# A merged attention stage: where the query and value projections stand beside the attended products, and the order of the drain

## The diff under test

Steps of the loop, on TensorE and in the matching order on ScalarE: in the even step the queries of the next group now come between scores and attended products; in the odd step two of the four value products do, and the other two stay behind. In the drain, `output(SG - 1)` comes ahead of `finish(SG - 2)`, with the waits on the shared PSUM tiles turned accordingly: the output waits for ScalarE's copies of y, the finish for the residual of the last group, the last base for VectorE's copies of the transposed y. VectorE's `choices` is split in two, `logits` (which empties the PSUM tiles) and `ranked` (the top 2), so that the residual of the last group goes ahead of `logits(SG - 2)`, and `ranked(SG - 2)` behind `hidden(SG - 1)`.

```diff
 # ScalarE
-            def values(it):
-                for i in range(NV):
+            def values(it, part=range(NV)):
+                for i in part:
...
                 for i in late_of(n):
                     late_heads(i)
+                if it + 1 < SG:
+                    if g == 0:
+                        queries(it + 1)
+                    else:
+                        values(it + 1, range(NV // 2))
                 if n >= 1:
                     numerators(n - 1)
                 if g == 0 and it + 1 < SG:
-                    queries(it + 1)
                     keys(it + 1)
...
                 if g == NG - 1 and it + 1 < SG:
-                    values(it + 1)
+                    values(it + 1, range(NV // 2, NV))
 # VectorE
-                        choices(it - 2)
+                        logits(it - 2)
+                        ranked(it - 2)
             residual(SG - 2)
             denominators(N - 1)
             reciprocals(N - 1)
             hidden(SG - 2)
-            choices(SG - 2)
             residual(SG - 1)
+            logits(SG - 2)
             x_tails(SG - 1)
             hidden(SG - 1)
-            choices(SG - 1)
+            ranked(SG - 2)
+            logits(SG - 1)
+            ranked(SG - 1)
 # TensorE, output(it)
+                    elif it < SG - 1:
+                        pe.wait_ge(yn_ok, (it - 1) * 2 + e + 1)
                     else:
-                        pe.wait_ge(yn_ok, (it - 1) * 2 + e + 1)
+                        pe.wait_ge(y_ok, it * C - e)
 # TensorE, base(cb), free(b)
+                    elif cb < SG - 1:
+                        pe.wait_ge(x2_ok, (cb + 1) * C - b)
                     else:
-                        pe.wait_ge(x2_ok, (cb + 1) * C - b)
+                        pe.wait_ge(yn_ok, cb * 2 - b)
 # TensorE, finish(cb)
                 pe.wait_ge(y_ok, cb * C + C)
+                if cb == SG - 2:
+                    pe.wait_ge(x2_ok, SG * C)
 # TensorE, the loop
                 scores(n)
+                if it + 1 < SG:
+                    if g == 0:
+                        queries(it + 1)
+                    else:
+                        values(it + 1, range(NV // 2))
                 if n >= 1:
                     attend(n - 1)
                 if g == 0:
                     if it + 1 < SG:
-                        queries(it + 1)
                         keys(it + 1)
...
                 else:
                     if it + 1 < SG:
-                        values(it + 1)
+                        values(it + 1, range(NV // 2, NV))
...
             attend(N - 1)
             base(SG - 2)
+            output(SG - 1)
             finish(SG - 2)
-            output(SG - 1)
             base(SG - 1)
             finish(SG - 1)
```

More of the change, by code:

```diff
@@ L875, in hidden, with logits @@
                 dve.tensor_tensor(ha_lo[:, :], ha, ha_hi[:, :].bitcast(F32), ALU.subtract).then_inc(ha_lo_ok, 1)
-            def choices(cb):
-                tiles = slice(cb * U, (cb + 1) * U)
+            def logits(cb):
                 dve.wait_ge(lm_ok, cb + 1)
@@ L888, in choices, with ranked @@
                                     ps_a[1 - i][:, :].rearrange("p (u d) -> p u d", u=2)).then_inc(yn_ok, 1)
+            def ranked(cb):
+                tiles = slice(cb * U, (cb + 1) * U)
                 dve.wait_ge(route, cb * (R + 1) + 1)
```

## What the kernel has to compute

```python
x = x + attn(cond(x, cond_8, ...), in_proj_weight, in_proj_bias, out_w, out_b)
x = x + ffn(cond2(x, cond_8, W_base, b_base, As, Bs), ...)

def attn(query, ...):            # L = 8 (batch axis), 256 sequences, 16 heads of 16
    q, k, v = split(query @ in_proj_weight.T + in_proj_bias)
    q, k = relu(q), relu(k)      # each also scaled by sin(theta) and cos(theta)
    kv = einsum('bshd,bshm->bhmd', k_, v)
    z = 1 / maximum(einsum('blhd,bhd->blh', q_, k_.sum(axis=1)), 1e-3)
    return einsum('blhd,bhmd,blh->blhm', q_, kv, z) @ out_w.T + out_b

def cond2(x, w, ...):            # a base product plus a low-rank one
    return x @ W_base.T + b_base + 2 * lora(x, As, Bs, w)

def ffn(x, ...):                 # a shared GEGLU MLP, and 12 experts, top 2 by logits
    logits = (x @ Wr + br) / 1.5
    ...
```

## Where the time went without the edit

| | |
|---|---|
| median of 3 runs | 1047.57 us |
| profiled execution | 1046.13 us |
| its span | 1043.3 us |
| mean granted TensorE clock | 0.975 of full |
| TensorE busy, share of the span | 973.3 us, 93% |
| VectorE, ScalarE, GpSimd busy | 66%, 58%, 32% |
| merged stage in the trace | about 436 to 580 us |

### Profiler output for the unedited kernel

One profiled execution on the slowest core, in us unless ns is written; L12 is line 12 of the kernel. 1 busy time (PEld: TensorE's weight loads), 2 busy tenths in 40 slices (PEclk: granted clock), 3 DMA queues, 4 the chain that ended last, 5 costly groups with the idle time before them and its releaser, 6 DMA issues. The chain is left out here.

```text
span 1043.3 us, 25874 instructions
## 1 busy us (share of the span) xinstructions
PE 973.3 (93%) x9414; PEld 936.3 (90%) x9414; DVE 693.3 (66%) x1220; ACT 609.0 (58%) x1207; POOL 329.0 (32%) x306
## 2 busy tenths in 40 slices
PE   6999999999999999788888899399999999999995
PEld 5999999999999999776766788299999999999995
DVE  5757475747575757546565533278888888888883
ACT  5646364646464646545322233188888888888882
POOL 0052000000000000055432462046666666666664
PEclk9999999999999999999988899789999999999998
DMA  7679151515171513302010233487777777777742
GB/s 257 208 219 324 51 192 62 193 62 192 62 259 66 182 62 122 82 15 73 16 37 35 82 129 94 127 314 228 235 233 231 233 231 231 232 231 232 231 131 30
DMA packets 58282, 162.29 MB, mean 156 GB/s; under 512 B 14593, under 2 KB 32770, under 8 KB 58082
## 3 DMA queue, kind: packets, MB, share of 16 engines
q1 hardware_dynamic: 45298, 138.98, 37.9%
q0 software_dynamic: 12912, 22.25, 9.9%
HBM read 138.31 MB, written 22.89 MB: 155 GB/s over the span
## 5 line engine op out<-in xcount | busy, mean ns | idle before, releaser
L1516 POOL TENSOR_TENSOR e_w_lo<-e_w_raw,e_w_hi 128x512 fp32r<-128x512 f32 x81 | 120.1, 1483 | 136.3 <-DVE e_w_lo L1612 126.4
L1556 ACT ACTIVATE e_w_hi<-e_w_raw 128x512 fp32r<-128x512 f32 x243 | 143.3, 623 | 4.1 <-DMA e_w_raw<-in_ffn_w 4.1
L670 POOL TENSOR_TENSOR b_v_pad<-attn_raw,rows_sb 128x128 f32<-128x128 f32 x32 | 13.5, 457 | 368.2 <-ACT attn_raw L749 368.2
L368 DVE TENSOR_TENSOR a_w_lo<-a_w_raw,a_w_hi 128x512 fp32r<-128x512 f32 x204 | 128.3, 685 | 1.4 <-ACT a_w_hi L287 1.4
L381 DVE SCALAR_TENSOR_TENSOR a_hid<-a_ps_u,a_w_col,a_g_act 128x512 f32<-128x512 f32 x96 | 72.1, 751 | 79.9 <-ACT a_g_act L303 79.8
L441 PE MATMUL a_ps_g<-a_x_hi,a_w_hi 128*128 128x256 f32 x384 | 109.7, 286 | 12.3 <-DVE a_x_lo L373 9.3
L303 ACT ACTIVATE a_g_act<-a_ps_g 128x512 f32<-128x512 f32 x96 | 57.3, 597 | 108.3 <-PE a_ps_u L443 108.3
L287 ACT ACTIVATE a_w_hi<-a_w_raw 128x512 fp32r<-128x512 f32 x204 | 112.6, 615 | 3.2 <-DMA a_w_raw<-in_cond_w 3.2
L384 DVE TENSOR_TENSOR a_h_lo<-a_hid,a_h_hi 128x512 fp32r<-128x512 f32 x96 | 66.5, 692 | 70.5 <-ACT a_h_hi L308 70.5
L460 PE MATMUL a_ps_d<-a_h_hi,a_w_hi 128*128 128x256 f32 x384 | 108.9, 284 | 2.1 <-DVE a_h_lo L384 2.1
L441 PE MATMUL a_ps_u<-a_x_hi,a_w_hi 128*128 128x256 f32 x384 | 109.2, 284 | 0.0
(11 more groups left out here) (212 smaller groups left out, 3152.8 us busy)
## 6 DMA issues: line engine op xcount, KB each, us to landing
e_w_raw<-in_ffn_w SPq DMA_DIRECT2D x81, 768.0 KB, 6.9
a_w_raw<-in_cond_w SPq DMA_DIRECT2D x68, 768.0 KB, 4.2
x_slots<-a_slots POOLq DMA_DIRECT2D x27, 258.0 KB, 5.6
e_x_raw<-x_slots SPq DMA_DIRECT2D x27, 258.0 KB, 2.8
e_b<-in_be POOLq DMA_DIRECT2D x27, 128.0 KB, 3.7
a_x_raw<-in_xT SPq DMA_DIRECT2D x8, 256.0 KB, 4.7
b_x<-in_xT SPq DMA_DIRECT2D x8, 256.0 KB, 4.2
x2d<-b_x SPq DMA_DIRECT2D x4, 512.0 KB, 3.6
```

The lines of the kernel that those rows point to most:

```text
L368: dve.tensor_tensor(w_lo[:, slot, cols], w_raw[raw][:, cols], w_hi[:, slot, cols].bitcast(F32), ALU.subtract).then_inc(w_lo_ok, 1)
L1516: pool.tensor_tensor(w_lo[:, slot, cols], w_raw[slot][:, cols], w_hi[:, slot, cols].bitcast(F32), ALU.subtract).then_inc(wd_lo_ok, 1)
L1556: act.activation(w_hi[:, slot, cols], w_raw[slot][:, cols], ACT.Copy).then_inc(w_hi_ok, 1)
```

## A guess before measuring

The prediction took the merged attention stage as bound by TensorE's own order of work plus its holes. From 1047.57 us it took 2.8 for holes and 0.5 for the drain: 1044.3 us, range 1040.0 to 1048.0.

## Timing with the edit

About level: a run takes 0.35% less time than it did.

The changed kernel takes 1043.85 us (median of 9 runs, 1041.63 to 1045.18) against 1046.98 us for the kernel before in the same rounds; the ratio is 0.9965, 95% interval [0.9954, 0.9975], that is about 3.7 us less. The profiled execution took 1043.16 us, its span is 1041.4 us (before 1046.13 and 1043.3), and the mean granted TensorE clock is 0.975 in both.

The account below looks back on a forecast made before the run.

Parts of the forecast that it names:

- the holes are instruction fetches, at fixed places in the stream: Attended products of the merged stage: holes 255 to 256 matmuls apart, read as TensorE running out of fetched instructions; 7.5 us.
- the split closes only the hole of step 3: Steps 1 to 5: twelve wide matmuls split the tiny-matmul run; only step 3's stretch takes them in, 1.3 us surely gained.
- a calmer fetch: Merged stage, steps 1 to 5: the fetch gets a calmer start, about 1.5 us more gained.
- the rule that a hole stays where a stretch of 128 matmuls lies wholly within the 192 tiny ones: Steps 1, 2 and 5: a stretch of 128 still lies wholly within the 192 attended matmuls, unlike step 3.
- the new drain gains 0.5 us: Drain: the 1.53 us hole hides behind the finish; waits for residual and copies of y give most back; 0.5 us gained.
- The sum: Whole kernel: 1047.57 less 2.8 for holes and 0.5 for the drain, 1044.3 us.
- The hole term: Attended products, steps 1 to 5: 2.8 us of 6.4 us of holes go, 1.3 surely and about 1.5 more.
- the drain term: Drain, from finish to last base: 0.5 us gained after new waits give back most of the hidden 1.53 us hole.
- The way to the other side: Merged stage and drain: holes stay whole, new waits add some 2 us, 1049.5 us; no chance of its own given.

## Looking back

### Why the prediction was right, and where two of its terms were off

The main cause: the new order takes holes out of TensorE's stream in which it had no instructions to run. With the new order of the steps alone, and the old drain, the kernel took 1043.70 us against 1047.57 us, ratio 0.9964 [0.9947, 0.9981]; the whole change gave 0.9965 [0.9954, 0.9975]. In the profiles the holes (idle time of TensorE in the merged stage in which it waited for nothing that the profile shows) fell from 8.5 us to 4.7 us, and 3.7 us of time went.

- **That the holes are instruction fetches, at fixed places in the stream: right.** Each hole of the stage in the traces before and after ends 1.2 to 1.6 us after the end of a 16384-byte instruction packet, and there is one packet for each 128 or so matmuls. (The distance of 255 to 256 matmuls is by the trace's count, in which a float32 matmul of the source is two.) With 64 matmuls of no use put ahead of the stage, the holes of steps 1, 2 and 5 of the kernel before moved from behind the 169th, 144th and 160th attended matmul to behind the 105th, 80th and 96th, the sum of the holes rose from 8.5 to 12.9 us, and the kernel became 0.49% slower [0.33%, 0.66%], although those 64 took only 1.20 us in a stretch in which TensorE waited 2.9 us anyhow. A part of that time is a lower clock (a mean of 0.970 against 0.973). A shift of 128 left the pattern of the changed kernel as it was.
- **That the split closes only the hole of step 3, with 1.5 us more from a calmer fetch, 2.8 us in all: under-sized.** In steps 1 to 3 and 5 holes of 6.4 us became 2.9 us, so 3.5 us went. Step 3 lost its 1.62 us and steps 1 and 5 kept a hole (1.82 and 1.09 us), as forecast. The step that failed was the rule that a hole stays where a stretch of 128 matmuls lies wholly within the 192 tiny ones of the attended products. In step 2 it still does, from behind the 4th to behind the 132nd, and yet the hole of 1.38 us is gone. The fetch isn't timed by that stretch alone. In step 2 of the changed kernel the packet started at 465.86 us, about 12 matmuls ahead of the stretch, and ended at 466.74 us, while wide matmuls were on TensorE until 467.92 us: the wide matmuls just ahead of the attended ones gave the fetch its time. In step 1 the stretch starts behind the 29th attended matmul; its packet came only at 459.19 us, in the middle of the attended products, and the hole stayed. That the fetch gets a calmer start in general isn't borne out: the hole of step 1 grew by 0.09 us, that of step 5 shrank by 0.55 us.
- **That the new drain gains 0.5 us, as the hole ahead of the last base hides behind the finish: the mechanism failed, and no gain was measured.** With the new drain alone the ratio was 1.0005 [0.9986, 1.0023], which can't tell 0.5 us from nothing. The hole of 1.53 us ahead of the last base didn't hide; a wait of 1.60 us for the tails on VectorE stands in its place, and 0.94 us for the residual is new, as forecast. The waits of the drain sum to 3.4 us where they were 2.8 us. Output and finish have changed places, and the thin work of finish now comes right ahead of the last base, whose 24 wide matmuls then ran at a granted clock of 0.67 (9.3 us) where they had 1.00 before (6.6 us), while the output that had run at 0.60 was spared it. The last base took 9.3 us with the new drain alone too. That the order of the work moved the clock wasn't isolated.
- **The sum: 1044.3 us forecast, 1043.85 us measured.** The hole term was 0.7 us too small (2.8 against 3.5 us), and the drain term of 0.5 us isn't borne out, so that the sum comes out closer than its terms is in part luck.
- **The way to the other side, new waits of 2 us for ScalarE's copies with the holes whole:** the holes were not whole, and the new order alone gave the full gain. The waits of the first projection matmul for ScalarE's queries were 0.7 us before and 0.2 us after.

What stays open: how many instructions ahead the fetch is asked for, and why one hole of step 6 is 3.1 us in both shifted kernels. Neither was isolated. What is left between holes and time may be the clock, which dropped in other places in each profile.

### What to carry to other kernels

Where a long run of tiny matmuls leaves holes that no semaphore explains, count matmuls between them, and look for an instruction packet that ends just ahead of each: if the distance is constant across different work (here 128 or a multiple), the likely cause is that the engine runs out of fetched instructions. Useless matmuls ahead of the run are a test of it: here 64 of them moved the holes by 64. Wide matmuls just ahead of the run or in it gave the fetch its time here. How much a reorder brings then depends on where the packet boundaries fall: the same change gained 3.7 us at one offset, and about 3 us between the two kernels shifted by half a packet, while the shift alone cost 5.1 us, a part of it by a lower clock. So a comparison of two kernels whose instruction counts ahead of such a run differ also measures that offset. A reorder of a drain has to be priced with the granted clock of its wide blocks, since here the wide block that came right behind the thin one ran at 0.60 to 0.67 in either order of the drain.

### What the runs showed of the hardware that was not expected

- 64 tiny matmuls, 32x64 with 128 columns, that all write one place in one PSUM tile took 12.02 us, 188 ns each (granted clock 0.58 in that stretch), and 128 of them 25.79 us (0.54); the same number, 64, spread over the four score tiles and their array positions took 1.20 us, 19 ns each (1.00). The clock can account for a factor of two at most. Which of the other two, place or array position, makes the difference wasn't separated.
- A float32 matmul of the source, 32 rows of scores or 128 rows of the router product, is two matmuls in the trace (32 scores in the source are x64, 8 router products x16).
- Instruction supply is a cost of its own in a stage that is otherwise bound by TensorE: up to 3.1 us in one hole, 4.7 to 12.9 us in the stage for the same useful arithmetic.
